# Turning round the eight-column products of three norm passes

## What was changed

For each chunk the eight weight columns become the stationary operand (one 128x8 piece per half of the 256 features) and the 256 tokens of the chunk stream past them, so the result is eight rows of 256 tokens in PSUM (`project`). ScalarE copies these rows to SBUF (`eight_rows`, one chunk later), and two small matmuls by an 8x8 identity turn them back into the old layout (`turn`, two chunks later). Two more semaphores per pass order this. The two router passes now share one set of semaphores, cleared between them.

```diff
@@ norm_act
                 act.activation(N.xT[:, s % 2], BK[s % 2][:, :], ACT.Copy).then_inc(N.xt, 1)
+                if s:
+                    eight_rows(i, s - 1)
+                elif not isinstance(i, int) or i:
+                    eight_rows(i - 1, 3)
+
+            def eight_rows(i, s):
+                c = 4 * i + s
+                need(act, N.back, c - 1)
+                act.wait_ge(N.pj, c + 1)
+                act.activation(N.lT[0:8, s % 2], BK[5 + s % 2][0:8, 0:2 * P], ACT.Copy).then_inc(N.lt, 1)
             chunks(act, body, between)
+            eight_rows(NC // 4 - 1, 3)
@@ norm_pe
             def project(i, s):
                 c = 4 * i + s
+                need(pe, N.lt, c - 1)
                 pe.wait_ge(N.xt, c + 1)
+                for k in range(KD):
+                    m = pe.matmul(BK[5 + s % 2][0:8, 0:2 * P], N.w8[:, k, :],
+                                  N.xT[:, s % 2].rearrange("p (b k t) -> p b k t", b=2, k=KD)[:, :, k, :],
+                                  start=k == 0, stop=k == KD - 1)
+                m.then_inc(N.pj, 1)
+
+            def turn(i, s):
+                c = 4 * i + s
+                pe.wait_ge(N.lt, c + 1)
                 for b in range(2):
-                    for k in range(KD):
-                        j = b * KD + k
-                        m = pe.matmul(dest[:, ds(c * 16 + b * 8, 8)], N.xT[:, s % 2, j * P:(j + 1) * P],
-                                      N.w8[:, k, :], start=k == 0, stop=k == KD - 1)
-                m.then_inc(N.pj, 1)
+                    t = pe.matmul(dest[:, ds(c * 16 + b * 8, 8)], N.lT[0:8, s % 2, b * P:(b + 1) * P], ident[0:8, 0:8],
+                                  start=True, stop=True)
+                t.then_inc(N.back, 1)
 
             def body(i, s):
+                later = not isinstance(i, int) or i
                 transpose(i, s)
                 if s:
                     project(i, s - 1)
-                elif not isinstance(i, int) or i:
+                elif later:
                     project(i - 1, 3)
+                if s >= 2:
+                    turn(i, s - 2)
+                elif later:
+                    turn(i - 1, s + 2)
             chunks(pe, body)
+            turn(NC // 4 - 1, 2)
             project(NC // 4 - 1, 3)
+            turn(NC // 4 - 1, 3)
@@ the waits of VectorE behind the three passes
-            dve.wait_ge(norm_a.pj, NC)
+            dve.wait_ge(norm_a.back, NC)
-            dve.wait_ge(norm_f[0].pj, NC)
+            dve.wait_ge(norm_f[0].back, NC)
-            dve.wait_ge(norm_f[1].pj, NC)
+            dve.wait_ge(norm_f[1].back, NC)
```

More of the change, by code:

```diff
@@ L199, in hybrid_block @@
         XT0 = XDT
+        LT0 = XDEC[:, 0].rearrange("p (s n) -> p s n", s=2)
         take = carve(PHASE)
@@ L284, in hybrid_block, with __init__ @@
         class Norm:
-            def __init__(self, tag, xnb, xt, w8, mean, rstd, keep, store):
-                self.xn, self.tr, self.xt, self.pj = (
-                    sem(f"{n}_{tag}") for n in ("normed", "transposed", "xt_ready", "projected"))
+            def __init__(self, tag, xnb, xt, lt, w8, mean, rstd, keep, store):
+                self.xn, self.tr, self.xt, self.pj, self.lt, self.back = (
+                    sem(f"{n}_{tag}") for n in ("normed", "transposed", "xt_ready", "projected", "rows_out", "turned"))
                 if keep:
@@ L293, in __init__, with semaphores @@
                 self.st = [sem(f"normed_stored{s}_{tag}") for s in range(4 if store else 0)]
-                self.xnb, self.xT, self.w8, self.mean, self.rstd = xnb, xt, w8, mean, rstd
+                self.xnb, self.xT, self.lT, self.w8, self.mean, self.rstd = xnb, xt, lt, w8, mean, rstd
                 self.keep, self.store = keep, store
+            def semaphores(self):
+                return [self.xn, self.tr, self.xt, self.pj, self.lt, self.back] + self.st
         def chunks(eng, body, between=()):
@@ L375, in hybrid_block @@
         wdt = WIN[:, :, DI + CONV:DI + CONV + H]
-        norm_a = Norm("a", XNB0, XT0, wdt, MEAN, RSTD, True, False)
+        norm_a = Norm("a", XNB0, XT0, LT0, wdt, MEAN, RSTD, True, False)
         wr8 = WR[:, :].rearrange("p (k n) -> p k n", k=KD)
@@ L393, in second_route, with second_norm @@
                 sp.sem_clear(s)
+        def second_norm(sp):
+            for s in norm_f[0].semaphores():
+                sp.sem_clear(s)
         def router_scratch(base):
@@ L401, in router_scratch @@
             r["XT"] = t(2 * 2 * D).rearrange("p (s n) -> p s n", s=2)
-            assert t.at[0] <= NQ // 2 * D
+            r["LT"] = split_rows(base[:, t.at[0]:t.at[0] + 2 * 2 * P], 2)
+            assert t.at[0] + 2 * 2 * P <= NQ // 2 * D
             for n in ("SC", "W", "SBI", "EQ", "OH1", "OH2", "M12", "INC", "RK", "EW"):
@@ L419, in hybrid_block @@
         G = router_scratch(KEEP)
-        norm_f = [Norm(f"f{f}", G["XNB"], G["XT"], wr8, MEAN, RSTD, False, True) for f in range(2)]
+        norm_f = [Norm("f", G["XNB"], G["XT"], G["LT"], wr8, MEAN, RSTD, False, True)] * 2
         def route_dve(dve, st, f):
@@ L831, in _ @@
             barrier(sp)
+            second_norm(sp)
             sp.wait_ge(loaded_b, 32)
```

## What the kernel has to compute

```python
x = u                                            # (2, 2048, 256)
x = x + mixer(layernorm(x), W_in, ...)           # dt = last 8 columns of layernorm(x) @ W_in.T
x = x + moe(layernorm(x), Wr, br, ...)           # scores = layernorm(x) @ Wr.T + br: 8 experts, top 2
x = x + attention(layernorm(x), w_qkv, ...)
x = x + moe(layernorm(x), Wr, br, ...)           # the same router and experts again
```

## Where the time went without the edit

| | us |
|---|---|
| median of 3 runs (2026.59 to 2042.75) | 2039.44 |
| the profiled execution, its own time | 2031.49 |
| its span | 2029.7 |
| first norm pass, TensorE's first to last product | 29 to 72 |
| second norm pass (router) | 576 to 630 |
| third norm pass (router) | 1526 to 1570 |
| a chunk's `xT` copy on ScalarE | 0.60 |
| four transposes in the expert stage, granted clock 1.00: start to next start | 0.43 |
| two products of 128x512 there, float32, granted clock 1.00: start to next start | 1.72 |

### Profiler output for the unedited kernel

The page is one execution under the profiler, slowest core; times in us unless marked ns, Lnnn a source line. Parts: engine busy times, 40 slices in busy tenths (PEclk is TensorE's granted clock), DMA queues, the critical chain, the costliest instruction groups (busy, mean ns, idle before and its releaser), DMA issues. The chain is left out here.

```text
span 2029.7 us, 33605 instructions
## 1 busy us (share of the span) xinstructions
PE 1745.9 (86%) x9192; PEld 1317.9 (65%) x9193; DVE 1324.0 (65%) x2536; ACT 749.8 (37%) x1485; POOL 723.5 (36%) x820
## 2 busy tenths in 40 slices
PE   3789999999745899999992799999977499999997
PEld 3777778777645566666661588888767366666664
DVE  5477767766667566666665677777763766666664
ACT  2377777677412222222221333333323022222222
POOL 2233322333200355555552423223310045555554
PEclk9999998889855799999996899999995599999999
DMA  4000000000184123332235000000017222223222
GB/s 137 1 1 0 0 0 0 0 0 0 34 321 164 29 48 47 48 49 48 47 47 176 1 1 0 0 0 0 0 36 264 83 45 47 47 47 47 47 47 37
DMA packets 78595, 98.95 MB, mean 49 GB/s; under 512 B 17472, under 2 KB 69952, under 8 KB 78048
## 3 DMA queue, kind: packets, MB, share of 16 engines
q0 software_dynamic: 27408, 38.22, 11.8%
q1 hardware_dynamic: 40192, 40.37, 5.9%
q10 hardware_dynamic: 10960, 19.92, 2.7%
HBM read 62.45 MB, written 36.05 MB: 49 GB/s over the span
## 5 line engine op out<-in xcount | busy, mean ns | idle before, releaser
L642 PE MATMUL BK<-W,KEEP 128*128 x1136 | 545.4, 603 | 2.4 <-ACT KEEP L668 2.4
L642 PEld LDWEIGHTS BK<-W,KEEP 128*128 128x128 f32 x1136 | 195.6, 191 | 152.3 <-issue 145.9
L677 ACT ACTIVATE HIDDEN_HI<-BK 128x512 fp32r<-128x512 f32 x142 | 84.9, 598 | 468.6 <-PE BK L652 468.6
L928 DVE SCALAR_TENSOR_TENSOR PHASE<-PHASE 128x256 f32<-128x256 f32 x288 | 133.9, 530 | 102.6 <-ACT PHASE L1238 102.6
L609 POOL COPY IDC<-IDX 128x1 int32 (+1 forms) x142 | 103.6, 730 | 255.6 <-SPq L145 237.1
L226 PE MATMUL BK<-W_HI,HIDDEN_HI 128*128 x568 | 171.7, 302 | 3.3 <-DVE HIDDEN_LO L742 3.3
L228 PE MATMUL BK<-W_HI,HIDDEN_LO 128*128 x568 | 159.6, 281 | 0.0
L227 PE MATMUL BK<-W_LO,HIDDEN_HI 128*128 x568 | 159.3, 281 | 0.0
L611 POOL DMA_INDIRECT KEEP<-xn_dram,IDC x142 | 143.7, 1012 | 41.8 <-POOL IDC L609 41.8
L684 DVE COPY GATE<-KEEP 128x1 f32 x142 | 21.8, 154 | 192.7 <-PE BK L642 192.7
L693 DVE TENSOR_TENSOR KEEP<-BK,X 128x512 f32<-128x512 f32 x142 | 98.3, 692 | 69.2 <-PE BK L642 69.2
(11 more groups left out here) (261 smaller groups left out, 4475.2 us busy)
## 6 DMA issues: line engine op xcount, KB each, us to landing
W<-in_w ACTq DMA_DIRECT2D x9, 1024.0 KB, 17.3
PHASE<-in_w ACTq DMA_DIRECT2D x2, 4096.0 KB, 16.3
xn_dram<-KEEP SPq DMA_DIRECT2D x32, 256.0 KB, 5.7
X<-in_b SPq DMA_DIRECT2D x2, 4096.0 KB, 12.1
X<-in_u SPq DMA_DIRECT2D x2, 2048.0 KB, 12.5
acc_dram<-X SPq DMA_DIRECT2D x2, 2048.0 KB, 10.4
X<-acc_dram SPq DMA_DIRECT2D x2, 2048.0 KB, 11.1
out<-X SPq DMA_DIRECT2D x2, 2048.0 KB, 10.4
```

What stands on the lines that cost most here:

```text
L642: i = eng.matmul(BK[2 * p + n][:, :], XTF[:, p, k, :], W1v[:, ds(e, 1), k, n * HF:(n + 1) * HF], start=k == 0, stop=k == KD - 1)
L677: eng.activation(HTH[:, p], BK[5][:, :], ACT.Copy).then_inc(r["hth"], 1)
L928: ins = dve.scalar_tensor_tensor(ACC[:, m], XB[:, m, :, s:s + P], CW[:, m, s:s + 1], ACC[:, m], ALU.mult, ALU.add)
```

## Measured

Slower: a run takes 1.2% more time than it did.

The changed kernel takes 2062.03 us (median of 4 runs, 2049.02 to 2068.06) against 2041.1 us before: a ratio of 1.0125, with a 95% interval of 1.0086 to 1.0163. The profiled execution took 2049.02 us, with a span of 2047.2 us.

What follows compares the result with a forecast made beforehand. TensorE was taken to set the pace of the norm passes: 34 chunks times about 1.0 us plus 3 us of tails on 2039 gave 2076, lowered to 2070 for doubts; predicted 2068 us, range 2020 to 2082.

Steps and rivals of the forecast that it cites:

- Slower, by 29 us: Whole kernel: 2068 us predicted after 2039; chance of slower by over 1% given as 0.60.
- The sum itself: Whole kernel: 34 chunks times about 1.0 us plus 3 us of pass tails, 37 us, giving 2076 us.
- two doubts that no row priced: Whole kernel: old weight loads may have been dearer, or the first pass half hidden; 2076 lowered to 2070 us.
- The two products of 256 tokens cost 1.7 to 2.0 us per chunk at the slow clock: Norm passes, TensorE: two wide products at 0.85 to 1.0 us each, replacing 1.57 us of eight-column products.
- The two turns look like half of the old products and cost 0.78 us: Norm passes, each chunk: turns add four instructions like the old ones at 0.196 us, about 0.78 us.
- The transposes keep their 0.88 us: Norm passes, each chunk: transposes stay at 0.88 us, so a chunk takes 3.4 to 3.7 us, 0.9 to 1.2 more.
- The clock stays at 0.50 in the pass, so 34 chunks pay: Norm passes: slow clock throughout; 14 first-pass, 14 last-pass and about 6 middle-pass chunks each lose about 1.0 us.
- The strongest way to the other side: Norm passes: wider streams raise the clock to 1.00, chunks take 1.7 to 2.1 us, total 2025 us; no separate chance given.
- The middle pass hides most of it behind its stores and leaves about six chunks: Middle norm pass: waits for stores hide most of the added chunk time, leaving about 6 chunks on the path.
- Each pass gains a copy and a turn at its end, 1 us: Tail of each norm pass: one more copy and turn, 1 us each, 3 us in all.

## Looking back

### Why the prediction was right, and where its sum was not

**The main cause: at 1.2 GHz the turned chunk costs 3.81 us against 2.45 us before, and the copies and turns help to keep TensorE at 1.2 GHz in many chunks.** With spare products in TensorE's waits, which held the granted clock at 1.00 in nearly all chunks, the changed kernel took 2032.65 us, a ratio of 0.9983 (0.9954 to 1.0013), although every copy and turn was still in it; without the spare products it was 1.0125. The same spare products in the kernel before changed nothing that shows (2036.67 us, 1.0004, 0.9973 to 1.0036). With copies and turns left out the changed kernel took 2019.7 us, 0.9903; behind a wait of 4.14 us in the first pass the clock was back up after one chunk, where with them it stayed down for about 20 us behind a wait of 2.36 us.

- *Slower, by 29 us.* The forecast was 2068 us after 2039; measured were 2062 after 2041, 21 us, so the direction held and the size came near. The sum itself had given 37 us; it was taken down on two doubts that no row priced. The place held too: the three passes gained 5.7, 10.0 and 1.6 us in the profiles.
- *The two products of 256 tokens cost 1.7 to 2.0 us per chunk at the slow clock.* They cost 1.80 us, against 1.57 for what they replace. Streaming 256 columns was no gain at that clock.
- *The two turns look like half of the old products and cost 0.78 us.* Too low: 0.96 us at the slow clock. The old rows priced an instruction with 128 columns stationary and eight streaming at 0.196 us; the turn's took about 0.24.
- *The transposes keep their 0.88 us.* Missed: with a wide product behind them it is 1.05 us from their start to the start of the product. A slow chunk was therefore 1.36 us dearer, and the forecast said 0.9 to 1.2.
- *The clock stays at 0.50 in the pass, so 34 chunks pay.* This step failed. In the profiled execution, the fastest of four, some 19 of the 48 chunks ran slow and about 22 ran fast, at 2.08 us, 0.37 below the old chunk at its slow clock. That the dearer slow chunk and the smaller number of them partly made up for each other was luck.
- *The strongest way to the other side: a risen clock, 1.7 to 2.1 us per chunk, 2025 us.* The mechanism exists, and the price of 2.08 us lies at the upper end of it. Held up by spare work, the kernel came to 2032.65 us where the kernel before stood at 2036.15, a difference that the measurement does not separate from none. Part of what a fast chunk saves is not on the path: in the third pass TensorE then waits 5.08 us for ScalarE's weight copies instead of 3.61.
- *The middle pass hides most of it behind its stores and leaves about six chunks.* Half of it was hidden: until the ninth chunk the pass took 28.02 us, against 28.04 before. The long wait ahead of that chunk was not for a store, though; VectorE was at the residuals and statistics of the second half of the tokens. The eight chunks behind it ran slow nearly to the end and cost 10.0 us, the largest loss of the three passes. The first pass had four chunks hidden in the same way, where the forecast had two: 11.48 us up to its fifth chunk, 11.49 before.
- *Each pass gains a copy and a turn at its end, 1 us.* Right: behind the last product TensorE waits 0.52 us for the copied rows and turns them in 0.61 us.

The Trainium skill, "TensorE: Matmul & The Clock Gate", section "What's actually happening", states that the clock has two levels, 1.2 and 2.4 GHz, and that activity releases the lower one. The two levels agree with this trace: turns of 0.96 and 0.54 us, products of 1.80 and 0.96. Activity cannot mean that TensorE is merely occupied: it was busy for 18.90 of 18.90 us in the first pass at a granted clock of 0.50. The same page, section "Seeing it yourself", warns that clock events in a profile can be unreliable and asks for a cross-check. This case bears the warning out by durations: the kernel before is listed at 1.00 in the first 43 us of its first pass, with transposes and products at the 0.88 and 1.57 us that they have where it is listed at 0.50.

What stays open: how the time of the unchanged stages depends on where the clock stands when they begin. The mixer took 490.7 us in one profile and about 503 in another. Copies were not taken out apart from turns. And why the clock came back up in the midst of one gapless row of turned chunks and not in another is not shown.

### What to carry to other kernels

Price a rewritten matmul at both levels of the clock, each from rows at that level, and then ask which level the new mix of instructions holds, since a form can be dearer at both and still win by holding the faster one. Here the turned chunk is dearer at either level, 3.81 against 2.45 us and 2.08 against 1.28 to 1.55 us; it is cheaper only where it runs fast and the old one ran slow. Small matmuls put between wide ones, with the copies that feed them, cost their own time and, here, the clock of the wide ones too. A sum that comes out near can hold two errors that cancel; count the slow and the fast chunks before calling the reasons right.

### What the runs showed of the hardware

- A TensorE without a gap is not enough to hold the fast clock. Transposes with the old eight-column products, started at 1.00 behind spare products, fell to 0.50 about 8 us later in the first pass, with TensorE busy 2.00 of 2.00 us in the window of the fall and 16.00 of 16.00 behind it; in the third pass they fell after about 2 us. The wide products with transposes alone held 1.00 over 16.00 us.
- With turns in each chunk both levels persist: 18.90 us gapless at 0.50, then 14.80 us at 1.00, and 21.40 us at 1.00 in another pass. In this kernel the clock fell behind waits of TensorE of 1.97, 2.36 and 5.08 us; a wait of 0.45 us left it up.
- Products with 128 columns stationary and only eight streaming scale with the clock as well: the four of a chunk took 1.57 us at 0.50 and 0.81 to 0.92 us, start to start, at 1.00.
